# Last attention of a four-element transformer block: five score banks, value products two slots later, loops written out

**Profiler page.** One profiled execution on the slowest core, in us unless ns is written; L12 is line 12 of the kernel. 1 busy time (PEld: TensorE's weight loads), 2 busy tenths in 40 slices (PEclk: granted clock), 3 DMA queues, 4 the chain that ended last, 5 costly groups with the idle time before them and its releaser, 6 DMA issues.

```text
span 601.2 us, 7926 instructions
## 1 busy us (share of the span) xinstructions
PE 517.0 (86%) x2535; PEld 284.7 (47%) x2535; DVE 358.6 (60%) x632; ACT 246.3 (41%) x438; POOL 122.3 (20%) x112
## 2 busy tenths in 40 slices
PE   6898668489989879989898899898979998986896
PEld 4565446211334457743245577333356762213684
DVE  1454444387676667777765677786756777723322
ACT  2455525212565331155752312557613117682311
POOL 0311442330121012232300122324001220000131
PEclk9999758655899979999999699999997999998799
DMA  9998333950013840010149200100591001000001
GB/s 292 368 391 300 108 128 114 239 120 2 1 46 115 220 95 1 2 36 1 53 138 233 48 1 0 35 1 1 165 232 21 1 0 37 2 1 0 1 0 35
DMA packets 43445, 53.80 MB, mean 89 GB/s; under 512 B 5856, under 2 KB 40416, under 8 KB 41504
## 3 DMA queue, kind: packets, MB, share of 16 engines
q1 hardware_dynamic: 42768, 52.61, 29.3%
q0 software_dynamic: 576, 0.79, 0.6%
q10 hardware_dynamic: 80, 0.13, 0.1%
HBM read 37.62 MB, written 15.73 MB: 89 GB/s over the span
## 4 chain that ended last, share of the span: by engine, by line
PE 55%; issue 18%; DVE 11%; DMA 8%; POOL 3%; ACT 3%; SPq 1%; DVEq 0%; POOLq 0%; ACTq 0%
PE ps L723 11%; PE ps L646 9%; PE ps L673 7%; DVE negmax L1036 5%; PE ps L728 5%; PE ps L705 4%; PE ps L663 4%; PE ps L501 3%; DMA dd_in<-in_L_cond_Wdd 2%; PE ps L709 2%; DMA dw_scr<-dw_out 2%; PE ps L512 1%; DMA kst<-qk_scr 1%; DMA dd_in<-in_L_cond_Wdu 1%; ACT probs L828 1%
## 5 line engine op out<-in xcount | busy, mean ns | idle before, releaser
L1036 DVE TENSOR_REDUCE negmax<-ps 128x1 f32<-128x512 f32 x256 | 163.5, 684 | 63.3 <-PE ps L646 61.9
L828 ACT ACTIVATE probs<-ps 128x512 f32<-128x512 f32 x256 | 137.4, 600 | 108.4 <-PE ps L663 107.9
L646 PE MATMUL ps<-kst,qst 96*128 96x512 bf16 x256 | 99.7, 422 | 20.2 <-DVE negmax L1036 9.7
L663 PE MATMUL ps<-qst,kst 98*128 98x512 bf16 x256 | 89.2, 394 | 5.0 <-ACT probs L828 4.9
L673 PE MATMUL ps<-probs,vaug 128*32 128x512 f32 x512 | 69.9, 619 | 6.0 <-ACT probs L828 4.3
L1241 POOL TENSOR_TENSOR acts<-act,acts 128x512 fp32r<-128x512 f32 x32 | 41.1, 1284 | 131.3 <-DVE acts L1115 131.3
L834 ACT ACTIVATE sg<-ps 128x512 f32<-128x512 f32 x32 | 19.1, 597 | 114.4 <-PE ps L728 114.4
L646 PEld LDWEIGHTS ps<-kst,qst 96*128 96x128 bf16 x256 | 22.6, 102 | 77.8 <-DVE negmax L1036 50.6
L663 PEld LDWEIGHTS ps<-qst,kst 98*128 98x128 bf16 x256 | 22.1, 99 | 75.5 <-ACT probs L828 60.0
L723 PE MATMUL ps<-ys,gw 128*128 128x512 f32 x128 | 42.6, 458 | 6.0 <-ACT ys L820 6.0
L501 PE MATMUL ps<-ident,dd_in 128*128 128x128 f32 x256 | 35.8, 298 | 8.8 <-DMA dd_in<-in_L_cond_Wdd 6.7
(11 more groups left out here) (150 smaller groups left out, 648.1 us busy)
## 6 DMA issues: line engine op xcount, KB each, us to landing
dd_in<-in_L_cond_Wdu SPq DMA_DIRECT2D x8, 1024.0 KB, 8.3
dd_in<-in_L_cond_Wdd SPq DMA_DIRECT2D x7, 1024.0 KB, 7.6
qst<-qk_scr SPq DMA_DIRECT2D x8, 768.0 KB, 6.1
kst<-qk_scr SPq DMA_DIRECT2D x8, 768.0 KB, 9.0
qk_scr<-qs SPq DMA_DIRECT2D x8, 384.0 KB, 4.8
qk_scr<-ks SPq DMA_DIRECT2D x8, 384.0 KB, 5.3
xnat<-in_x SPq DMA_DIRECT2D x4, 512.0 KB, 6.7
qk_scr<-qs SPq DMA_DIRECT2D x8, 256.0 KB, 5.0
```

The lines of the kernel that those rows point to most:

```text
L646: pe.matmul(ps[:, bank, :], qst[0:KMAX, h, t * P:(t + 1) * P], kst[0:KMAX, h, :], start=True, stop=True).then_inc(max_ready, 1)
L663: pe.matmul(ps[:, 4 + t % 3, :], kst[0:KALL, 4 * g + j, kt * P:(kt + 1) * P], qst[0:KALL, 4 * g + j, :], start=True, stop=True).then_inc(s ...
L828: nc.scalar.activation(probs[:, s % NPR, j, :], ps[:, 4 + t % 3, :], ACT.Exp, scale=SCALE).then_inc(exp_done, 1)
L1036: nc.vector.tensor_reduce(negmax[:, h, t:t + 1], ps[:, bank, :], AX_X, ALU.max, negate=True).then_inc(max_read, 1)
```

**Timings so far.**

| what | value |
|---|---|
| time, median of 3 runs (lowest to highest) | 597.99 us (597.53 to 598.88) |
| time of the profiled execution | 603.03 us |
| its span | 601.2 us |
| mean granted TensorE clock, as a share of full speed | 0.914 |
| TensorE busy | 517.0 us, 86% |
| VectorE busy | 358.6 us, 60% |
| ScalarE busy | 246.3 us, 41% |
| GpSimd busy | 122.3 us, 20% |

**Reference program.**

```python
def _attention(x, W_q, W_k, W_v, W_o):
    q = split(x @ W_q.T)
    k = split(x @ W_k.T)
    v = split(x @ W_v.T)
    attn = softmax(scale * einsum('bnqd,bnkd->bnqk', q, k), axis=-1)
    o = einsum('bnqk,bnkd->bnqd', attn, v)
    return o.transpose(0, 2, 1, 3).reshape(b, l, dm) @ W_o.T

x = _L0_cond_ref(x, cond_256, ...)                 # adapter with generated weights
x = x + a_alpha * _attention(_ada_rmsnorm(x, ...), ...)
return x + f_alpha * _swiglu(_ada_rmsnorm(x, ...), ...)
```

**Modification.** In the last element, from score t = 8 on (step 2), the scores go round five banks (6, 2, 3, 4, 5) and each waits for the exponential of the score that last used its bank. There the value products of the step before stand behind score j = 3 and its maximum, not behind j = 1; "uturn" and "unorm" of a head group both stand in half step 8g + 9. So that the last element's first two steps, which run in the body of the element before, can differ too, all loops over elements are written out as Python loops, and dynamic slices become plain ones.

```diff
+        IN_LAST = {4: ["moved"]}
+        for g in range(G - 1):
+            IN_LAST[8 * g + 9] = [f"uturn{g}", f"unorm{g}"]
+
+        def in_att(b, h):
+
+            return (IN_LAST if b == B - 1 else IN_ATT).get(h, ())
...
+        def score_bank(b, t):
+
+            return (6, 2, 3, 4, 5)[(t - 8) % 5] if b == B - 1 and t >= 8 else 4 + t % 3
+
+        def score_before(b, t):
+
+            return max((q for q in range(t) if score_bank(b, q) == score_bank(b, t)), default=None)
...
-                    if t >= 3:
-                        pe.wait_ge(exp_done, 64 * b + t - 2)
-                    pe.matmul(ps[:, 4 + t % 3, :], kst[0:KALL, 4 * g + j, kt * P:(kt + 1) * P], qst[0:KALL, 4 * g + j, :],
+                    if score_before(b, t) is not None:
+                        pe.wait_ge(exp_done, 64 * b + score_before(b, t) + 1)
+                    pe.matmul(ps[:, score_bank(b, t), :], kst[0:KALL, 4 * g + j, kt * P:(kt + 1) * P], qst[0:KALL, 4 * g + j, :],
                               start=True, stop=True).then_inc(score_ready, 1)
...
-                        if j == 1 and s >= 1:
+                        if j == (3 if b == B - 1 else 1) and s >= 1:
                             values(b, s - 1)
...
-                        step(b, s, lambda h: stages(IN_ATT.get(h, ()), front, back, b, more))
+                        step(b, s, lambda h: stages(in_att(b, h), front, back, b, more))
...
-                with pe.Fori(0, B - 1) as b:
+                for b in range(B - 1):
                     body(b, True)
...
-                    nc.scalar.activation(probs[:, s % NPR, j, :], ps[:, 4 + t % 3, :], ACT.Exp, scale=SCALE).then_inc(exp_done, 1)
+                    nc.scalar.activation(probs[:, s % NPR, j, :], ps[:, score_bank(b, t), :], ACT.Exp, scale=SCALE).then_inc(exp_done, 1)
```

More of the change, by code:

```diff
@@ L256, in cvec @@
         def cvec(kind, b, c):
-            return conds[:, kind, bass.ds(2 * b + c, 1)]
+            return conds[:, kind, 2 * b + c:2 * b + c + 1]
         LEAD, UNITS, STEPS = 34, 4, 4 * G
@@ L346, in load_x @@
                 def load_x(f):
-                    sp.dma_start(xnat[:], x[bass.ds(f, 1)].rearrange("b (t p) d -> p (b t) d", p=P)).then_inc(x_loaded, 16)
+                    sp.dma_start(xnat[:], x[f:f + 1].rearrange("b (t p) d -> p (b t) d", p=P)).then_inc(x_loaded, 16)
                 def load_dw(f, m, loaded):
                     for e in range(2):
-                        src = dw_scr[m, bass.ds(2 * f + e, 1)].rearrange("o c r n -> r (o c) n")
+                        src = dw_scr[m, 2 * f + e:2 * f + e + 1].rearrange("o c r n -> r (o c) n")
                         dst = dwl[e:P:2, m * D:(m + 1) * D].rearrange("p (c n) -> p c n", c=2)
@@ L414, in body @@
                     sp.sem_inc(passed_s, 1)
-                    sp.dma_start(out[bass.ds(b, 1)].rearrange("b (t p) d -> p (b t) d", p=P), onat[:]).then_inc(out_stored, 16)
+                    sp.dma_start(out[b:b + 1].rearrange("b (t p) d -> p (b t) d", p=P), onat[:]).then_inc(out_stored, 16)
                     sp.wait_ge(out_stored, 16 * b + 16)
@@ L482, in _ @@
                     turns(0, entries(s))
-                with sp.Fori(0, B - 2) as b:
+                for b in range(B - 2):
                     body(b, True, True)
@@ L841, in s_hid @@
                         for c in range(DC):
-                            nc.scalar.activation(xb[:, c, :], xb[:, c, :], ACT.Identity, bias=aob[:, bass.ds(b, 1), c]).then_inc(bias_added, 1)
+                            nc.scalar.activation(xb[:, c, :], xb[:, c, :], ACT.Identity, bias=aob[:, b:b + 1, c]).then_inc(bias_added, 1)
                 def s_xcopy(f, first):
@@ L911, in _ @@
                 first_front(front)
-                with sc.Fori(0, B - 1) as b:
+                for b in range(B - 1):
                     body(b, True)
@@ L1092, in s_back_rows @@
                     for c in range(DC):
-                        nc.vector.scalar_tensor_tensor(yn[:, c, :], xb[:, c, :], gamma38[:, bass.ds(2 * b + c, 1)], ps[:, 7, :],
+                        nc.vector.scalar_tensor_tensor(yn[:, c, :], xb[:, c, :], gamma38[:, 2 * b + c:2 * b + c + 1], ps[:, 7, :],
                                                        ALU.mult, ALU.mult).then_inc(yn_scaled, 1)
@@ L1164, in _ @@
                 first_front(front)
-                with dve.Fori(0, B - 1) as b:
+                for b in range(B - 1):
                     body(b, True)
@@ L1250, in body @@
                     for h in range(2 * AHEAD, 2 * STEPS):
-                        stages(IN_ATT.get(h, ()), front, back, b, more)
+                        stages(in_att(b, h), front, back, b, more)
                     stages(MID, front, back, b, more)
@@ L1255, in _ @@
                 first_front(front)
-                with pool.Fori(0, B - 1) as b:
+                for b in range(B - 1):
                     body(b, True)
```

**Predicted.** After the last attention's maxima, ScalarE's 2.07 us for four exponentials was to bound each step; -4.0 - 0.3 + 0.1 = -4.2 us gave 593.8 us. No formal range: about 600 us if instruction loads stall, clock a microsecond either way.

**After the run.** The kernel now needs 1.0% less time.

| kernel | median (lowest to highest) | runs |
|---|---|---|
| before | 597.99 us (596.43 to 598.88) | 5 |
| changed | 591.61 us (590.61 to 595.91) | 5 |

The ratio is 0.9899, 95% interval 0.9874 to 0.9924: faster by 6.4 us. The profiled execution of the changed kernel took 595.91 us with a span of 593.8 us, against 603.03 and 601.2 us before.

The account below looks back on a forecast made before the run.

Parts of the forecast that it names:

- the main step: Last attention after the maxima: five banks let four scores precede the products; step falls from 2.57 to about 2.07 us.
- eight shorter steps after the maxima: Last attention, after the maxima: 8 steps x 0.50 us of ScalarE idle removed, 4.0 us gained, all on the path.
- the hand-over: Last attention, where maxima end: one more value group stands behind the scores, up to 0.99 us gained, 0.3 counted.
- nothing while the maxima run: Last attention during the maxima: VectorE busy 2.48 us, idle 0.83 us a cycle, order unchanged, so no gain counted.
- nothing from the written-out loops: Loops over elements: products keep a 3.31 us pitch across the jump back, as without a jump, so no gain counted.
- the later normalization: Last attention: normalization of a head group moved later, may cost 0.1 us.
- The feared way to slower: First three elements: longer straight programs stall on instruction loads, some 2 us each, about 600 us; no chance given.

**Why the prediction came near: the main step held, and four terms were off.**

The prediction was 593.8 us, by 4.0 us from eight shorter steps after the maxima, 0.3 us at the hand-over, nothing while the maxima run, nothing from the written-out loops, and 0.1 us lost to the later normalization. Measured were 591.61 us, from 597.99.

**The main cause is the last attention: ScalarE no longer runs dry after the maxima, and this held.** A step issues four scores on TensorE, an exponential on ScalarE for each, and one group of value products; after the maxima the value groups come 1.97 us apart instead of 2.56, and ScalarE does its last 32 exponentials in 15.89 us without a gap, where they took 20.62 us with an idle of 0.50 us in every step. With the loops kept and only the last attention changed the kernel took 594.18 us, beside 598.94 before on that chip.

**It takes both halves of the change, as the prediction's argument needed.** The prediction said that the old products hold TensorE while ScalarE waits for the next scores, and that with five banks all four scores can go ahead of them. Five banks with the products at their old place left steps at 2.56 us and the kernel at 596.33, against 596.74 with the loops alone. The later products with three banks gave 2.40 us and 595.61. Only together do they reach 1.97. The Trainium skill (Perfetto Trace Analysis, Optimizing Tensor Performance, Matmuls) advises rotating independent matmul groups through different PSUM banks so that the evacuation overlaps the next matmuls; here rotation alone freed nothing, because TensorE's order stood in the way, with an idle of 0.53 us before each value group.

**The gain of the eight steps was too small.** It was counted as 8 steps x 0.50 us = 4.0 us, and measured at ScalarE it is 20.62 - 15.89 = 4.73 us. The 2.07 us taken as ScalarE's least for four exponentials contain the whole length of the last one, 0.60 us. But exponentials in a row start only (2.07 - 0.60) / 3 = 0.49 us apart, so in the run of 32 four of them take 15.89 / 8 = 1.99 us.

**The hand-over from the maxima had the wrong sign, and one place cost more.** The first exponential of the first step without maxima starts 25.99 us after the transposes of the result of the element before, instead of 24.68, so 1.31 us are given back. Of these, 0.77 us belong to what had been priced at 0.1 us. The transpose of a head group's result on VectorE moved half a step later and now stands directly ahead of its normalization, and the two together keep VectorE from the next maxima: the pitch between the fourth and the fifth value group is 4.17 us, and 3.40 with the normalization half a step later. The other 0.54 us stand where a gain of 0.3 us had been counted. TensorE now waits 0.82 us for the last maximum with the value products still to come; before, the products stood ahead of that point and no such wait shows. That this wait is all of the 0.54 us is not shown. The cycle of the maxima itself kept its 3.31 us, so "nothing while the maxima run" held apart from this. The net of the last attention is 4.73 - 1.31 = 3.42 us, below the 4.2 that had been forecast for the whole.

**The step that failed: "nothing from the loops".** It rested on two things: no gap at the jump back, and a cycle of 3.31 us inside the loop as outside. Both are true and both look at places where a wait for data can hide everything else. With only the loops written out the kernel took 596.74 us instead of 598.94 (ratio 0.9957, interval 0.9933 to 0.9981), and runs with the same mean granted clock show the gain too. The attention stages of elements two and three show a part that no clock explains, 67.45 and 67.46 us in a loop and 67.14 to 67.19 written out, all at the full clock. In them three single gaps shrink by 0.08 to 0.13 us; the largest, from 0.59 to 0.46 us, is ahead of an add on VectorE whose operand's address depends on the element. So the cost sits at single places of the stage and not at the jump. That instructions which handle the loop's variable make it fits with 1116 fewer instructions in the profile, but is not shown.

**So that the number came near is in part luck.** The last attention gave 0.8 us less than forecast, and the loops, counted as nothing, gave some 2 us.

**What stays open.** Three attentions at 0.28 us would make 0.8 us of the 2.2. The rest can lie in the three feed-forwards ahead of the last one. Together they take 150.6 us in both traces with loops and 148.3 to 149.4 us in the five written out, so 1.3 to 2.3 us less. At a granted clock of 0.93 one of them takes 49.9 us with the loop and 49.1 to 49.6 written out, at 0.90 it is 50.8 and 50.4. The order is right at either clock, but where the clock drops within the stage differs from trace to trace, and these runs do not say which instruction pays. A difference that no part of the change explains lies behind the last attention: the sums of squares before the second norm took 2.83 us before, 1.95 in the changed kernel, and 2.95 with the loops alone.

**The feared way to slower did not come.** The prediction named straight programs that stall on their instruction loads as the strongest way to the other side, at about 600 us. On the larger of the two queues for instruction loads the packets rose from 12 to 20, and the kernel with only the loops written out was faster. The Trainium skill (Runtime: NRT & Kernel Launch, Instruction fetch mechanics) says that prefetch is sequential and that a taken branch to a place outside the loaded window has to wait for its fetch. That the straight programs ran without loss agrees with the first half; of the second these traces show nothing on TensorE, as the value products keep 3.31 us across the jump.

**To carry to other kernels.**

When one engine feeds another through a ring of buffers and has other work to do in between, look at what stands between two fills in its program order as well as at the number of buffers: here the ring's depth and the order had to change together. Moving one piece of work later in a step moves all that waits for it, so price the stage that is not to gain as well (here it gave back 1.31 of 4.73 us). Take the pitch of instructions in a row from their starts, and not from the length of a short group, which contains the last one's tail. And to price a loop, do not look at the jump alone: compare a whole stage at the same clock with the loop and without.

**Not expected of the hardware.**

A stage inside a loop, at the full granted clock and with the same work, took 67.45 or 67.46 us in the loop and 67.14 to 67.19 us written out, in every trace of either kind. Exponentials of 128 x 512 in a row start 0.49 us apart though each lasts 0.60 us, while the start of one and the score that waits for its end are 0.65 us apart.
